# Second pass of a graph layer: one-hot blocks stationary on both sides, sums kept as rows and transposed for the gates

## What was changed

In the second pass the one-hot block becomes the stationary operand and the rows move, 256 columns at a time, so that an entry takes 4 products of 128x256 in place of 8 of 128x128, and PSUM holds nodes by features. The incoming edge weight is multiplied into the one-hot block on VectorE (four instructions of 128x128 in place of one of 128x512); the scaling copies on ScalarE and their two buffers go, TensorE reads the gathered rows, and GpSimd's ring waits for TensorE. The sums are kept as rows. For each chunk TensorE transposes 10 blocks a side into PSUM, and ScalarE copies them back over the same place: of the outgoing sums as additional parts among the gate parts, of the incoming sums ahead of the first gates (two chunks) and in the chunks' loop (three).

```diff
+def part_list():
+
+    def turns(g):
+        return [("turn", g, w) for w in range(3)]
+
+    parts = turns(0)
+    for g in range(NG):
+        parts += turns(g + 1) if g + 1 < NG else []
+        parts += [("gate", g, q) for q in range(8)]
+    return parts
+
+
+PARTS = part_list()
...
-        AIN = cut(F0, 0, KC, NP)
+
+        AIN_ROWS = cut(F0, 0, NB, C)
+        AIN = [cut(F0, g * GB * C, KC, GN) for g in range(NG)]
         VROW = cut(F1, 0, NB, KC, P + 1)
-        AOUT = cut(F1, 0, KC, NP)
+        AOUT_ROWS = cut(F1, 0, NB, C)
+        AOUT = [cut(F1, g * GB * C, KC, GN) for g in range(NG)]
 
         XMIX = cut(F0, 0, NB, C)
 
-        YSUM = [AOUT[:, 0], AOUT[:, 1], OG[:, 0], OG[:, 1]]
+        def ysum(m, g):
+            return AOUT[g][:, m, :] if m < 2 else OG[:, m - 2, g * GN:(g + 1) * GN]
...
-                    gp.wait_ge(s_gs, group_entries(q - 4))
+                    gp.wait_ge(s_b2, group_entries(q - 4))
...
-                g, q = divmod(n, 8)
+                kind, g, q = PARTS[n]
+                if kind == "turn":
+                    b = part_bank(n)
+                    if q == 0:
+                        last = part_bank(n + 2)
+                        after_turns([b, part_bank(n + 1), last], full[last].n + 1)
+                    full[b].want(act)
+                    if q < 2:
+                        act.activation(AOUT[g][:, q, 0:GN - P], bank[b][:, 0:GN - P], ACT.Copy).then_inc(free[b], 1)
+                    else:
+                        act.activation(AOUT[g][:, :, GN - P:GN], bank[b][:, 0:KC * P].rearrange("p (k n) -> p k n", k=KC),
+                                       ACT.Copy).then_inc(free[b], 1)
+                    return
                 m, h = divmod((q + 4) % 8, 2)
...
-            for i, (outs, parts) in enumerate(slot_plan()):
+                act.activation(ysum(m, g)[:, h * HN:(h + 1) * HN], bank[b][:, 0:HN], ACT.Copy).then_inc(free[b], 1)
+
+            plan_2 = slot_plan()
+            for i, (outs, _) in enumerate(plan_2):
                 g = group_of(entry(act, 0, i))
...
-                slot = (g & 3) * (QC * C)
-                if i >= 2:
-                    act.wait_ge(s_b2, i - 1)
-                act.wait_ge(s_pick, i + 1)
-                act.wait_ge(s_gl, g + 1)
-                apart(act)
-                for j in range(QC):
-                    at = (slot + j * C).with_bounds(min_val=j * C, max_val=3 * QC * C + j * C)
-                    last = act.activation(GW_ROWS[i % 2][:, j, :], GATHF[:, ds(at, C)], ACT.Copy, scale=RELW[:, i % 4, j:j + 1])
-                last.then_inc(s_gs, 1)
...
-                for n in range(max(parts.start - PART_BANKS, 0), parts.stop - PART_BANKS):
+                for n in plan_2[i - 4][1] if i >= 4 else ():
                     gate_part(n)
-            for n in range(8 * NG - PART_BANKS, 8 * NG):
-                gate_part(n)
+            for _, parts in plan_2[ENT - 4:]:
+                for n in parts:
+                    gate_part(n)
...
+            def columns_in(g):
+
+                banks = [(turn_no[0] + k) % 8 for k in range(3)]
+                after_turns(banks, full[banks[2]].n + 1)
+                columns(AIN[g])
+
             act.wait_ge(s_wc, 1)
+            columns_in(0)
+            columns_in(1)
...
+                if g + 2 < NG:
+                    columns_in(g + 2)
...
+            turned = [[] for _ in range(NG)]
+
             def gate_part(n):
 
-                g, q = divmod(n, 8)
+                kind, g, q = PARTS[n]
+                if kind == "turn":
+                    turned[g].append(transposes(lambda j: AOUT_ROWS[:, g * GB + j, :], q))
+                    return
+                if q == 0:
+                    taken(turned[g])
                 m, h = divmod((q + 4) % 8, 2)
                 seg = slice(g * GN + h * HN, g * GN + (h + 1) * HN)
-                pairs = [(WC[1][:, k, m * P:(m + 1) * P], AOUT[:, k, seg]) for k in range(KC)]
+                pairs = [(WC[1][:, k, m * P:(m + 1) * P], AOUT[g][:, k, h * HN:(h + 1) * HN]) for k in range(KC)]
...
+                g = group_of(entry(pe, 0, i))
+                slot = (g & 3) * (QC * C)
                 pe.wait_ge(s_ohw, i + 1)
-                pe.wait_ge(s_gs, i + 1)
-                for k in range(KC):
-                    for j in range(QC):
-                        last = mm(bank[i % 2][:, k * P:(k + 1) * P], GW_ROWS[i % 2][:, j, k * P:(k + 1) * P], OHW[i % 2][:, j, :],
-                                  start=j == 0, stop=j == QC - 1)
+                pe.wait_ge(s_gl, g + 1)
+                apart(pe)
+                for j in range(QC):
+                    at = (slot + j * C).with_bounds(min_val=j * C, max_val=3 * QC * C + j * C)
+                    last = mm(bank[i % 2][:, 0:C], OHW[i % 2][:, j, :], GATHF[:, ds(at, C)], start=j == 0, stop=j == QC - 1)
                 last.then_inc(s_b2, 1)
                 for c in outs:
                     if c >= 2:
                         pe.wait_ge(s_ca, c - 1)
                     pe.wait_ge(s_ohc, c + 1)
-                    for k in range(KC):
-                        for j in range(QC):
-                            last = mm(bank[2 + c % 2][:, k * P:(k + 1) * P], CROW[c % 4][:, j, k * P:(k + 1) * P], OHC[c % 2][:, j, :],
-                                      start=j == 0, stop=j == QC - 1)
+                    for j in range(QC):
+                        last = mm(bank[2 + c % 2][:, 0:C], OHC[c % 2][:, j, :], CROW[c % 4][:, j, 0:C],
+                                  start=j == 0, stop=j == QC - 1)
...
+            def turns_in(g):
+                return [transposes(lambda j: AIN_ROWS[:, g * GB + j, :], which) for which in range(3)]
+
             def gates(g):
+                taken(turned_in[g])
                 for q in range(8):
                     m, h = GATE_ORDER[q // 2], q % 2
-                    seg = slice(g * GN + h * HN, g * GN + (h + 1) * HN)
-                    product(HN, [(WC[0][:, k, m * P:(m + 1) * P], AIN[:, k, seg]) for k in range(KC)])
-
+                    product(HN, [(WC[0][:, k, m * P:(m + 1) * P], AIN[g][:, k, h * HN:(h + 1) * HN]) for k in range(KC)])
+
+            turned_in = [turns_in(0), turns_in(1)]
...
+                if g + 2 < NG:
+                    turned_in.append(turns_in(g + 2))
...
-                v.tensor_tensor(OHW[i % 2], ramp[:, :].unsqueeze(1).to_broadcast([P, QC, P]),
-                                REL[:, i % 4, :].unsqueeze(2).to_broadcast([P, QC, P]), ALU.is_equal).then_inc(s_ohw, 1)
+                for j in range(QC):
+                    last = v.tensor_scalar(OHW[i % 2][:, j, :], ramp[:, :], REL[:, i % 4, j:j + 1], RELW[:, i % 4, j:j + 1],
+                                           ALU.is_equal, ALU.mult)
+                last.then_inc(s_ohw, 1)
...
-                at0 = (tile_at(entry(dve, 0, i), C) >> 1).with_bounds(min_val=0, max_val=(NB - 1) * P)
+                at0 = tile_at(entry(dve, 0, i), C)
                 dve.wait_ge(s_b2, i + 1)
                 if i:
                     dve.wait_ge(s_b2a, i)
-                o = AIN[:, :, ds(at0, P)]
-                v.tensor_tensor(o, o, bank[i % 2][:, 0:KC * P].rearrange("p (k n) -> p k n", k=KC), ALU.add).then_inc(s_b2a, 1)
+                o = F0[:, ds(at0, C)]
+                v.tensor_tensor(o, o, bank[i % 2][:, 0:C], ALU.add).then_inc(s_b2a, 1)
                 for c in outs:
                     if c + 1 < ENT:
                         onehots_out(c + 1)
-                    at1 = tile_at(entry(dve, 1, c), P)
+                    at1 = (tile_at(entry(dve, 1, c), P) << 1).with_bounds(min_val=0, max_val=(NB - 1) * C)
                     dve.wait_ge(s_cm, c + 1)
                     if c:
                         dve.wait_ge(s_ca, c)
-                    o = AOUT[:, :, ds(at1, P)]
-                    v.tensor_tensor(o, o, bank[2 + c % 2][:, 0:KC * P].rearrange("p (k n) -> p k n", k=KC), ALU.add).then_inc(s_ca, 1)
+                    o = F1[:, ds(at1, C)]
+                    v.tensor_tensor(o, o, bank[2 + c % 2][:, 0:C], ALU.add).then_inc(s_ca, 1)
```

More of the change, by code:

```diff
@@ L102, in slot_plan @@
             left = ENT - s
-            products = -(-(8 * NG - made) // left)
+            products = -(-(len(PARTS) - made) // left)
         slots.append((range(done, upto), range(made, made + products)))
         done, made = upto, made + products
-    assert done == ENT and made == 8 * NG
+    assert done == ENT and made == len(PARTS)
     return slots
@@ L190, in gps_layer @@
         OHC = [cut(RING, o, QC, P) for o in (2 * QE, 3 * QE)]
-        GW_ROWS = [cut(RING, o, QC, C) for o in (4 * QE, 6 * QE)]
         CROW = [cut(RING, 4096 + s * GST_N, QC, GW) for s in range(4)]
@@ L351, in gps_layer @@
         s_gl = sem("groups_gathered")
-        s_gs = sem("gathered_rows_weighted")
         s_b2 = sem("in_sums_multiplied")
@@ L858, in part_bank, with after_turns @@
                 return 8 - PART_BANKS + n % PART_BANKS
+            def after_turns(banks, n):
```

(26 more changed lines are left out.)

## What the kernel has to compute

```python
h = batch_norm(xn)
feat_in, feat_out = h @ W_in + b_in, h @ W_out + b_out
a_in  = segment_sum(feat_in[src] * iw[:, None], dst)
a_out = segment_sum(feat_out[dst] * ow[:, None], src)
xi = concatenate((a_in, a_out), axis=1) @ W_x2i + b_x2i
hh = h @ W_h2h
i_i, i_n = split(xi, 2, axis=1);  h_i, h_n = split(hh, 2, axis=1)
gate, new = sigmoid(i_i + h_i), tanh(i_n + h_n)
gnn = new + gate * (h - new)
x = x + gnn + mix(xn)
return x + ffn(layer_norm(x))
```

## Baseline

| | |
|---|---|
| time, median of 3 runs | 1426.46 us (1415.36 to 1428.99) |
| the profiled execution | 1427.47 us, span 1425.7 us |
| busy, share of the span | PE 86%, POOL 60%, DVE 46%, ACT 40% |
| gathers of the second pass (line 686), first to last | 608.9 to 1142.1 us |
| chain that ended last, by engine | PE 51%, POOL 18%, issue 15%, DMA 6% |
| granted clock of TensorE, 650 to 1150 us | 0.97 to 1.00 |

### Profiler output for the unedited kernel

How to read it: one execution, slowest core, us unless ns; L and a number is a source line. 1 busy time by engine, 2 the same in 40 slices (tenths; PEclk the granted TensorE clock), 3 DMA queues, 4 the chain that set the end, 5 groups by cost and what they waited for, 6 DMA issues and landing times.

```text
span 1425.7 us, 28192 instructions
## 1 busy us (share of the span) xinstructions
PE 1224.7 (86%) x7237; PEld 1011.4 (71%) x7237; DVE 650.1 (46%) x1479; ACT 567.1 (40%) x1490; POOL 848.4 (60%) x870
## 2 busy tenths in 40 slices
PE   2466779888889999558898999899999998999977
PEld 1344557666677777357898999899988876666755
DVE  5874323332535433424454555555533335453432
ACT  6222334333522333233444445555555553224312
POOL 4677777777767765677777777777776711100100
PEclk9986899999999999879999999999999999999979
DMA  6465576666769996567777878788843300100100
GB/s 185 135 208 185 196 228 222 213 220 225 231 200 366 303 289 226 177 217 234 248 243 229 253 247 266 246 259 260 259 145 93 105 13 19 37 28 10 38 19 17
DMA packets 120356, 259.98 MB, mean 182 GB/s; under 512 B 22402, under 2 KB 46856, under 8 KB 120200
## 3 DMA queue, kind: packets, MB, share of 16 engines
q1 hardware_dynamic: 81256, 153.84, 34.9%
q0 software_dynamic: 37632, 103.01, 21.7%
q10 hardware_dynamic: 1312, 1.31, 0.3%
HBM read 196.36 MB, written 61.74 MB: 181 GB/s over the span
## 4 chain that ended last, share of the span: by engine, by line
PE 51%; POOL 18%; issue 15%; DMA 6%; DVE 4%; ACT 3%; ACTq 2%; POOLq 2%; DVEq 0%; SPq 0%
PE low_banks L1207 13%; PE bank L1002 12%; POOL XROW L686 12%; PE low_banks L1236 6%; POOL rows_by_source L674 6%; PE low_banks L1002 6%; DMA XROW<-xn_rows,source_rows 4%; PE low_banks L1245 3%; PE bank L1097 3%; ACT rings L889 2%; PE bank L1160 2%; DMA rows_by_source<-rings,places_by_source 2%; POOLq L660 1%; ACTq L409 1%; DVE AGG_in L1389 1%
## 5 line engine op out<-in xcount | busy, mean ns | idle before, releaser
L674 POOL DMA_INDIRECT rows_by_source<-rings,places_by_source x392 | 404.7, 1032 | 157.1 <-issue 115.5
L686 POOL DMA_INDIRECT XROW<-xn_rows,source_rows x392 | 395.7, 1010 | 138.7 <-issue 106.5
L1207 PE MATMUL low_banks<-XROW,rings 128*128 x984 | 277.7, 431 | 67.5 <-ACT rings L850 35.6
L889 ACT ACTIVATE rings<-XROW,small 128x256 f32 x492 | 209.7, 496 | 257.0 <-POOLq L690 185.2
L1236 PE MATMUL low_banks<-rings 128*128 128x128 f32 x1968 | 245.9, 279 | 48.8 <-ACT rings L889 48.7
L1236 PEld LDWEIGHTS low_banks<-rings 128*128 128x128 f32 x1968 | 235.7, 195 | 58.0 <-issue 53.2
L848 ACT ACTIVATE rings<-low_banks x123 | 125.6, 1021 | 362.3 <-PE low_banks L1207 265.2
L1207 PEld LDWEIGHTS low_banks<-XROW,rings 128*128 128x128 f32 x984 | 198.2, 212 | 99.7 <-issue 71.7
L1245 PE MATMUL low_banks<-rings 128*128 128x128 f32 x1968 | 237.0, 277 | 0.0
L1245 PEld LDWEIGHTS low_banks<-rings 128*128 128x128 f32 x1968 | 229.5, 194 | 0.2 <-issue 0.2
L1487 DVE SCALAR_TENSOR_TENSOR rings<-rings,target_no 128x512 f32<-128x512 f32 x123 | 91.3, 744 | 130.6 <-PE low_banks L1207 125.2
(11 more groups left out here) (326 smaller groups left out, 1374.0 us busy)
## 6 DMA issues: line engine op xcount, KB each, us to landing
rings<-rows_by_source SPq DMA_DIRECT2D x123, 514.0 KB
rings<-edges_by_target SPq DMA_DIRECT2D x123, 512.0 KB, 5.2
rows_by_source<-rings,places_by_source POOLq DMA_INDIRECT x392, 4.4
XROW<-xn_rows,source_rows POOLq DMA_INDIRECT x392
xn_rows<-XROW SPq DMA_DIRECT2D x5, 640.0 KB, 8.9
x_plus_mix_rows<-AGG_in SPq DMA_DIRECT2D x5, 640.0 KB, 8.6
x_again<-x_plus_mix_rows SPq DMA_DIRECT2D x5, 640.0 KB, 4.4
AGG_in<-in_x SPq DMA_DIRECT2D x4, 640.0 KB, 8.1
```

The costliest lines, as they stand in the source:

```text
L674: gp.indirect_dma_start(row_dram[:, :], On(ap=ADDR[:, k:k + 1], axis=0), GST[q % 4][:, j, :], None).then_inc(s_sc[q % 4], 16)
L686: gp.indirect_dma_start(GATH[q % 4][:, j, :], None, xn_dram[:, :], On(ap=SRCI[:, k:k + 1], axis=0)).then_inc(s_ga[q % 4], 16)
L889: last = act.activation(GW_ROWS[i % 2][:, j, :], GATHF[:, ds(at, C)], ACT.Copy, scale=RELW[:, i % 4, j:j + 1])
L1207: last = mm(low[:, ds((slot + (j * C + 1)).with_bounds(min_val=j * C + 1, max_val=1025 + j * C), C - 1)], OHT[i % 2][:, j * P:(j + 1) * P] ...
```

## On the chip

Change in run time: +0.64%.

The kernel became a little slower: 1429.85 us median of 14 runs (1424.83 to 1435.98) against 1420.32 us (1413.57 to 1428.99, 14 runs), ratio 1.0064 with a 95% interval of 1.0039 to 1.0089. The profiled execution after took 1428.64 us, span 1426.9 us.

What follows compares the result with a forecast made beforehand. The second pass was taken as bound by GpSimd's gathers until about 971 us, then by TensorE, which mostly bounds the rest too. Minus 8 plus 19 gave 11 us at most, taken as plus 7: 1433 us, 8 in 10 between 1413 and 1450.

Steps and rivals of the forecast that it cites:

- within 1% as the likeliest case: Whole kernel: chance 0.63 for within 1%, 0.13 for faster by over 1%, 0.24 for slower by over 1%.
- a pass 8 us faster: Second pass: minus 4 us from wider products and minus 4 us from rows reaching TensorE sooner.
- transposes 19 us dearer: 100 new transposes: plus 11 us among gate parts, plus 5 ahead of the first gates, plus 3 in later chunks.
- the 4 us between: Whole kernel: the sum of 11 us was lowered to 7, since transposes can follow each other faster than 0.25 us.
- the first 4 us: TensorE-bound stage of the second pass: about 72 entries take 1.73 us in place of 1.79, minus 4 us.
- The second 4: Second pass: without scaling copies rows reach TensorE about 2 us sooner, GpSimd may wait less than 17.5 us; minus 4 us.
- adds a little to VectorE, which has room: Second pass, VectorE: the one-hot block with its weight adds a little work; no time was counted for it.
- The scaling copies were off the chain: Second pass, ScalarE: the 209.7 us of scaling copies that go were not on the chain of waits.
- 50 transposes among the gate parts: Outgoing sums, where TensorE is full: 50 transposes at no more than 0.25 us each, plus 11 us.
- The incoming transposes cost 5 us ahead of the gates and 3 us in the chunks' loop: Incoming sums: 20 transposes ahead of the first gates, plus 5 us; 30 later, with ScalarE's copies, plus 3 us.
- the gap that was to take up part of the 30 in the loop: Gates and FFN: 30 transposes partly fill TensorE's wait for VectorE, 7.0 us over five groups, leaving plus 3 us.
- The strongest way to the other side: Second pass: gathers run without the ring's waits, TensorE's stage starts 20 to 25 us sooner, kernel ends at 1415 us.

## Looking back

### Why the prediction came out as it did

The prediction was 1433 us, 7 us slower, within 1% as the likeliest case; the kernel took 1429.85 us and lost 9.5 us. The main cause of the loss is as forecast: the transposes that the new layout of the sums needs, with their copies, cost more than the pass gains. Left out on both sides the kernel took 1413.74 us, 18 us less than the change in the same series (1431.64 us) and 7.6 us less than the kernel before (1421.35 us). By an estimate from the mean granted clock (0.943 in 23 executions of the change, 0.947 in 26 of before, 0.946 with the transposes left out) some 6 us of the loss come as lower clock; whether the transposes bring that about isn't shown. That forecast and result lie so close is in part luck. The forecast added up a pass 8 us faster and transposes 19 us dearer, 11 us in all, and then took 7, without working out the 4 us between. In this sum two terms had the wrong size, and the errors nearly cancelled; a third had the right size, but in part for a wrong reason. And it started from a median of three runs, 1426.46 us, where 14 runs gave 1420.32.

- *The pass gains 8 us: 4 by wider products, 4 because rows reach TensorE sooner without the scaling copies.* The kernel without the transposes gained 7.6 us, 6.4 of them in the traced second pass (548.9 us in place of 555.3). An entry did go from 1.79 to 1.73 us, and some 70 entries lie where TensorE has no gap, so the first 4 us stand. The second 4 didn't show: with the scaling copies put back and the one-hot block still made by TENSOR_SCALARs, the kernel took 1431.5 us, as much as the change (1431.64 us). In their place stands a term that the prediction put at nothing ("adds a little to VectorE, which has room"): it had looked at VectorE's time and not at what VectorE's instruction does to GpSimd. A gather that starts while VectorE runs the one-hot TENSOR_TENSOR (two inputs in SBUF, 0.68 us) can take up to 1.47 us; the delayed ones end 0.8 us after that instruction. Beside a TENSOR_SCALAR it took at most 1.06 us in the change (17 of 109 over 0.97), beside an addition with an input in PSUM 0.95. The mean gather fell from 1010 to 994 ns in the change. The kernel before, with nothing changed but four TENSOR_SCALARs in place of one TENSOR_TENSOR, was 6.0 us faster by its median (ratio 0.9952, 0.9929 to 0.9975); its mean gather fell to 970 ns, but its traced pass was only 0.8 us shorter. So how much of the change's 7.6 us this term makes up stays open.
- *The scaling copies were off the chain.* Right, by the 1431.5 us above. With the TENSOR_TENSOR put back as well the kernel took 1459.85 us (ratio 1.0256). So the wider products, with the scaling left on ScalarE, would have cost 38 us instead of 10, had VectorE's instruction not changed too: the traced pass grew by 27.1 us against the kernel that differs from it in that instruction alone, and the mean gather from 992 to 1061 ns, which is 27 us over 392 gathers. Delayed gathers, at 1.42 us and a gap of 0.30, had come in step with entries of 1.73 us. That the equal periods are what makes them meet so often is read from the timeline; no run varied the period alone.
- *50 transposes among the gate parts, at most 0.25 us each, 11 us.* Fifty times 1.97 us / 8 is 12.3 us, so the 11 was already a little low for the price. They cost 6 us (1419.55 against 1413.74 us, with several us of noise, but the traced passes differ by 5.3): eight of them take 0.87 us, 0.11 each, 5.4 us for 50. The row that priced them, eight transposes of the mixed sums in 1.97 us, stood behind a wait of 4.1 us for VectorE, and the granted clock was at half there. The stretch of that row in the trace of before, then the stretch of eight new transposes in the trace of the change:

```profile
1179.30:1181.30 2.00, 1.98 (x10) 1.98 (x11) 1.18 (x4) 0.00 (x0) 0.00 (x0) 0.50 0.00 0
```

```profile
1068.50:1069.40 0.90, 0.90 (x10) 0.90 (x9) 0.66 (x3) 0.53 (x3) 0.86 (x1) 1.00 0.47 146
```

  The granted clock is the third figure from the end: 0.50, 1.2 GHz, in the first, and 1.00, 2.4 GHz, in the second. The price was read at the other level.
- *The incoming transposes cost 5 us ahead of the gates and 3 us in the chunks' loop.* They cost 12 us (1431.64 against 1419.55 us, with some 6 us of noise). The traces show 4.0 us ahead of the gates, and 1.91 us in each of the three chunks that have them: at full clock, from the first transpose of the mixed sums to the first product of the expert logits, 13.93 us where it was 12.02. Together that is 9.7 us. The traces don't place the other 2; the mean granted clock, 0.943 with the incoming transposes and 0.945 without, could hold them. The step that failed is the gap that was to take up part of the 30 in the loop, 7.0 us of waiting for VectorE taken as spread over five chunks. The waits of TensorE before, 1160 to 1430 us (us in total, times, longest), say otherwise:

```profile
PE low_banks L1011 <- DVE rings L1814: 7.0, 1, 7.0
```

  It is one wait, in the last chunk, where no incoming transpose stands. In the other chunks TensorE has the next chunk's gates to do and doesn't wait there, so its 1.1 us of transposes count in full, and the copies back lengthen its next wait for ScalarE's copies from 1.00 to 1.82 us.
- *The strongest way to the other side: gathers run without the ring's waits, TensorE's stage starts 20 to 25 us sooner, and the kernel ends at 1415 us.* It did not come: GpSimd waited 13.3 us for TensorE in place of 17.5 us for ScalarE, and its gathers reached over 529.9 and 533.0 us in two traces, 533.2 before. TensorE's stage without a gap began at 954 us in one trace of the change but at 972 in the other, 974 before.

On the gathers that VectorE holds up, the Trainium skill says in "GPSIMD Engine Reference", § Specifications, that GpSimd's SBUF interfaces are shared with VectorE, and contention comes with VectorE instructions in a two-port mode or with two SBUF inputs. The timelines agree for the latter (0.95 us beside nothing, up to 1.47 beside the TENSOR_TENSOR). But no run separates the second SBUF input from the length of the instruction: additions of 0.42 us that read PSUM delay no gather, and TENSOR_SCALARs, of some 0.3 us each, up to 0.1 us. In "SBUF — State Buffer", § Who interferes with whom, the Trainium skill tells of a probe in which a tensor_tensor didn't stall DMAs, and infers that it leaves free what the generation of descriptors needs. For these indirect gathers, which take their list of rows from SBUF, the runs show that the issuing instruction is held up.

### What to carry to other kernels

- Price a short TensorE instruction from a row in a stretch with the same granted clock as the place it goes to (a transpose was 0.25 us at 0.50 and 0.11 us at 1.00). And before a wait is counted as room, look how many times it occurs: a total of 7.0 us over five chunks was one wait, in a chunk that got none of the new work.
- Where GpSimd issues gathers beside VectorE, short instructions with one SBUF tensor and a scalar column can beat a long one with two SBUF tensors though they take longer together: with wide products and the scaling on ScalarE, 112.2 us of VectorE in place of 84.3 us made the kernel 28 us faster (1431.5 against 1459.85 us).
- If two traces differ by less than the medians do, compare the granted clock of the stages before looking for a cause, and see where each traced execution lies among the times of its kernel.

### What the runs showed of the hardware that was not expected

- A gather that started 0.03 to 0.45 us after the one-hot TENSOR_TENSOR of 0.68 us took up to 1.47 us in place of 0.95, and each that took over 1.05 us ended 0.80 to 0.83 us after it (660 to 960 us, six traces). Beside TENSOR_SCALARs (128x128, fp32, two scalar columns, 351 ns on average) the longest took 1.06 us.
- The same work behind the pass has 24.4 us of (1 - granted clock) in one execution and 12.7 us in another, with TensorE as busy ahead of one fall; that accounts for ends 11.3 us apart.
- Transposes of 128x128 fp32 follow each other every 0.11 us at a granted clock of 1.00 (eight in 0.87 us), though each shows as about 272 ns.
